# Two mixture-of-experts loops: a new order of gate, weighing and choice in group 0, and a choice split in two

**Trace summary.** One profiled execution on the slowest core, in us unless ns is written; L12 is line 12 of the kernel. 1 busy time (PEld: TensorE's weight loads), 2 busy tenths in 40 slices (PEclk: granted clock), 3 DMA queues, 4 the chain that ended last, 5 costly groups with the idle time before them and its releaser, 6 DMA issues.

```text
span 621.5 us, 10200 instructions
## 1 busy us (share of the span) xinstructions
PE 561.3 (90%) x3448; PEld 289.5 (47%) x3448; DVE 406.1 (65%) x1179; ACT 310.3 (50%) x559; POOL 280.8 (45%) x372
## 2 busy tenths in 40 slices
PE   7889696699989989999999999999899999997883
PEld 6576433583323323333334659934233333467641
DVE  5744679576878976776777656575498443447566
ACT  4325764527534344354354646475455555336484
POOL 5600623244434455599598500462244424436253
PEclk9998898579999989999999998999999999999896
DMA  4730000033434432443440100041472230000001
GB/s 124 127 60 2 2 0 1 1 69 98 111 72 101 103 76 69 103 102 69 97 106 1 34 1 1 2 117 31 100 150 61 70 75 16 1 2 1 2 2 69
DMA packets 33044, 34.61 MB, mean 56 GB/s; under 512 B 11304, under 2 KB 20544, under 8 KB 32928
## 3 DMA queue, kind: packets, MB, share of 16 engines
q1 hardware_dynamic: 32992, 33.95, 24.5%
HBM read 32.50 MB, written 1.44 MB: 55 GB/s over the span
## 4 chain that ended last, share of the span: by engine, by line
PE 49%; DVE 7%; POOL 4%; issue 2%; ACT 1%; DVEq 0%; POOLq 0%
PE ps L2716 9%; PE ps L2706 9%; PE ps L1995 5%; PE ps L1987 4%; PE ps L2061 4%; PE ps L2837 3%; PE ps L2431 3%; PE ps L3147 2%; POOL out_acc L1584 1%; PE ps L2377 1%; PE ps L2407 1%; PE ps L2421 1%; DVE ST L489 1%; PE ps L3158 1%; POOL dw_out L1697 1%
## 5 line engine op out<-in xcount | busy, mean ns | idle before, releaser
L1584 POOL TENSOR_TENSOR out_acc<-out_acc,tok_tmp 128x512 f32<-128x512 f32 x88 | 113.3, 1287 | 144.5 <-DVE tok_tmp L2584 73.1
L1914 ACT ACTIVATE act_pair<-ps 128x1024 f32<-128x1024 f32 x64 | 65.5, 1024 | 106.0 <-PE ps L1987 106.0
L1987 PE MATMUL ps<-tokP,w_raw 64*128 64x512 f32 x256 | 69.3, 618 | 1.6 <-DVE XIN L1414 1.3
L1995 PE MATMUL ps<-tokP,w_raw 64*128 64x512 f32 x256 | 64.3, 615 | 1.2 <-DVE hid_four L1805 1.2
L2706 PE MATMUL ps<-tokP,w 64*128 64x512 f32 x256 | 63.9, 616 | 0.4 <-ACT hid_four L2650 0.4
L1811 DVE TENSOR_TENSOR tok_tmp<-ps,disp_all 128x512 f32<-128x512 f32 x60 | 41.1, 688 | 30.0 <-PE ps L2061 22.7
L2650 ACT ACTIVATE hid_four<-ps,b 128x1024 f32<-128x1024 f32 x32 | 34.0, 1110 | 29.5 <-PE ps L2706 29.5
L2584 DVE SCALAR_TENSOR_TENSOR tok_tmp<-ps,b,disp_all 128x512 f32<-128x512 f32 x28 | 21.0, 750 | 40.6 <-PE ps L2716 36.9
L509 POOL TENSOR_TENSOR nmean<-mean2x,neghalf 128x8 f32<-128x8 f32 x21 | 5.1, 245 | 90.8 <-DVE var L496 90.8
L1805 DVE TENSOR_TENSOR tok_split<-act_pair,ps 128x1024 f32<-128x1024 f32 x32 | 38.9, 1214 | 10.2 <-ACT act_pair L1914 4.2
L2650 ACT ACTIVATE tok_split<-ps,b 128x1024 f32<-128x1024 f32 x32 | 33.9, 1110 | 23.2 <-PE ps L2706 23.2
(11 more groups left out here) (462 smaller groups left out, 1055.4 us busy)
## 6 DMA issues: line engine op xcount, KB each, us to landing
disp_all<-disp_dram SPq DMA_DIRECT2D x44, 512.0 KB, 6.5
w_raw<-in_L_ffn_w SPq DMA_DIRECT2D x4, 512.0 KB, 9.1
disp_all<-disp_dram SPq DMA_DIRECT2D x4, 384.0 KB, 5.5
XIN<-in_x SPq DMA_DIRECT2D x4, 256.0 KB, 3.6
w_raw<-in_L_ffn_W SPq DMA_DIRECT2D x2, 512.0 KB, 6.1
out<-XIN SPq DMA_DIRECT2D x4, 256.0 KB, 2.2
fc_raw<-in_L_conv_upfc_w SPq DMA_DIRECT2D x1, 512.0 KB, 5.0
w<-in_L_ffn_w SPq DMA_DIRECT2D x1, 512.0 KB, 9.6
```

Source lines behind the costliest of these rows:

```text
L1584: pool.tensor_tensor(out_acc[i % 2][:, :], out_acc[i % 2][:, :], weighed[p % 2], ALU.add).then_inc(mm["acc"].sem, 1)
L1914: act.activation(act_pair[n % 2][:, :], ps[:, 0:2, :].rearrange("p r s -> p (r s)"), ACT.Silu).then_inc(mm["act"].sem, 1)
L1987: last = pe.matmul(ps[:, r, :], w12_raw[half(r), 0, e, :], tokP[half(r), i * CHUNK:(i + 1) * CHUNK], start=True, stop=True)
L1995: last = pe.matmul(ps[:, h2_bank(n) + r, :], w12_raw[half(r), 1, e, :], tokP[half(r), i * CHUNK:(i + 1) * CHUNK], start=True, stop=True)
```

**Starting point.**

| what | value |
|---|---|
| time, median of 3 runs | 625.46 us (624.61 to 626.58) |
| profiled execution, its own time | 623.37 us |
| its span | 621.5 us |
| TensorE busy | 561.3 us (90%) |
| VectorE busy | 406.1 us (65%) |
| ScalarE busy | 310.3 us (50%) |
| GpSimd busy | 280.8 us (45%) |
| granted TensorE clock, mean | 0.951 |

**Task.**

```python
# second feed-forward block: 16 experts, hidden size 128
logits = jnp.einsum('bsd,de->bse', x, gate_w) + gate_b
top_probs, top_idx = jax.lax.top_k(jax.nn.softmax(logits, axis=-1), 2)
top_probs = top_probs / jnp.sum(top_probs, axis=-1, keepdims=True)
dispatch = jnp.sum(jax.nn.one_hot(top_idx, n_experts) * top_probs[..., None], axis=-2)
hidden = jax.nn.silu(jnp.einsum('bsd,edh->bseh', x, w1)) * jnp.einsum('bsd,edh->bseh', x, w2)
expert_out = jnp.einsum('bseh,eho->bseo', hidden, w3)
return jnp.einsum('bseo,bse->bso', expert_out, dispatch)
# third feed-forward block: 8 experts, hidden size 256, the two best of softmax(xt @ Wr + br)
h = jax.nn.gelu(jnp.einsum('end,edh->enh', xe, W1) + b1[:, None, :], approximate=False)
y = jnp.einsum('enh,ehd->end', h, W2) + b2[:, None, :]
out = (weights[:, :, None] * sel).sum(axis=1)
```

**Change tried.** In group 0 of e1, VectorE weighs one earlier expert ahead of each gate and puts two or three steps of group 1's choice behind it; normalisation, transposed tokens and logits move up; the choice of group 1 is transposed at expert 9, and that of groups 2 and 3 at expert 14 of group 1 instead of expert 10. In e2 the choice of groups 1 to 3 becomes one for group 1 and one for groups 2 and 3, the latter transposed in group 1.

```diff
@@ -1781,14 +1781,13 @@
             act.activation(w1_6[:, f, :], w1_raw[:, f, :], ACT.Copy, scale=lng[:, f:f + 1]).then_inc(prep["scaled"].sem, 1)
         E1_PAIRED = 10
-        E1_CHOICE_AT = {(0, 12): 1, (1, 10): 2}
+        E1_CHOICE_AT = (1, 14)
         def h2_bank(n):
             return 6 if n >= E1_PAIRED and n % 2 else 2
-        E1_FIRST_OUT = {1: (0,), 2: (1,), 6: (2, 3), 7: (4, 5), 8: (6,), 9: (7,)}
-        E1_FIRST_W = {6: (0, 1), 7: (2, 3), 8: (4, 5), 9: (6,)}
+        E1_FIRST_OUT = {1: 0, 2: 1, 4: 2, 5: 3, 6: 4, 7: 5, 8: 6, 9: 7}
         def e1_vector(dve):
@@ -1823,15 +1822,14 @@
                 gate(0, 1)
                 e1_bn(dve, 3)
                 for e in range(2, E1_PAIRED):
-                    for x in E1_FIRST_W.get(e, ()):
-                        weigh(0, x)
+                    if e >= 4:
+                        weigh(0, e - 4)
                     gate(0, e)
-                    for step in {5: (0, 1, 2), 6: (3, 4), 7: (5, 6), 8: (7, 8)}.get(e, ()):
+                    for step in {4: (0, 1), 5: (2, 3, 4), 6: (5, 6, 7), 7: (8, 9, 10), 8: (11, 12, 13)}.get(e, ()):
                         choose(dve, ch1, 1, step)
+                choose(dve, ch1, 2, 0)
+                weigh(0, E1_PAIRED - 4)
                 weigh(0, E1_PAIRED - 3)
-                choose(dve, ch1, 2, 0)
-                for step in (9, 10):
-                    choose(dve, ch1, 1, step)
             def paired(i, e, prev):
@@ -1840,11 +1838,13 @@
                 gate(i, e)
                 if prev is None:
                     if e == E1_PAIRED:
-                        choose(dve, ch1, 1, 11)
+                        choose(dve, ch1, 2, 1)
                         weigh(i, e - 2)
+                    else:
+                        choose(dve, ch1, 2, 3 if e == 12 else 5)
                 else:
                     if prev == 0:
-                        for step in {0: (1, 2), 2: (5, 6), 8: (9, 10)}.get(e, ()):
+                        for step in {0: (7,), 2: (9,), 8: (11,), 12: (13,)}.get(e, ()):
                             choose(dve, ch1, 2, step)
                     for step in {4: (0, 1, 2, 3), 6: (0, 1, 2, 3)}.get(e, ()):
                         chunk_stats(dve, 2 * prev + (e == 6), X, m["d_var"], step)
@@ -1854,16 +1854,14 @@
                     weigh(prev, E1 - 1)
                 gate(i, e + 1)
                 if prev is None:
-                    if e == E1_PAIRED:
-                        for step in (12, 13):
-                            choose(dve, ch1, 1, step)
+                    choose(dve, ch1, 2, e - E1_PAIRED + 2)
                     for t in {12: (0, 1, 2, 3), 14: (4, 5, 6, 7, 8)}.get(e, ()):
                         dw_place(dve, t)
                 else:
                     for step in {4: (4, 5), 6: (4, 5)}.get(e, ()):
                         chunk_stats(dve, 2 * prev + (e == 6), X, m["d_var"], step)
                     if prev == 0:
-                        for step in {0: (3, 4), 2: (7, 8), 8: (11, 12, 13)}.get(e, ()):
+                        for step in {0: (8,), 2: (10,), 8: (12,)}.get(e, ()):
                             choose(dve, ch1, 2, step)
                     if prev == 0 and e == 10:
                         prep_gates(dve)
@@ -1915,26 +1913,22 @@
                     if prev is None:
                         if e == 1:
                             choice_scalar(act, ch1, 0)
-                            norm(1, low)
                         if e == 2:
                             choice_move(act, ch1, 0, 7)
-                            norm(1, high)
-                        if e in (3, 5, 8):
-                            tokens({3: 1, 5: 2, 8: 3}[e])
-                        if e in (3, 4):
-                            norm(2, low if e == 3 else high)
-                        if e in (6, 7):
-                            norm(3, low if e == 6 else high)
+                        if e in (3, 5, 7):
+                            tokens((e - 1) // 2)
+                        if e in (0, 1, 2, 3, 4, 6):
+                            norm(*{0: (1, low), 1: (1, high), 2: (2, low), 3: (2, high), 4: (3, low), 6: (3, high)}[e])
+                        if e == 7:
+                            choice_scalar(act, ch1, 1)
                         if e == 9:
-                            choice_scalar(act, ch1, 1)
-                        if e == 12:
-                            choice_move(act, ch1, 1, 5)
+                            choice_move(act, ch1, 1, 7)
                         if e >= E1 - E2:
                             prep_scalar(act, e - (E1 - E2))
                         continue
-                    if prev == 0 and e == 4:
+                    if prev == 0 and e == 2:
                         choice_scalar(act, ch1, 2)
-                    if prev == 0 and e == 10:
+                    if (i, e) == E1_CHOICE_AT:
                         choice_move(act, ch1, 2, 5)
                     if e in (9, 11):
                         chunk_norm(act, 2 * prev + (e == 11), m["d_rstd"], m["d_u"])
@@ -2007,22 +2001,23 @@
                         pe.wait_ge(*m["x3"](G))
                     if e == 2:
                         choice_transpose(pe, ch1, 0, 7)
-                    if e in (3, 5, 8):
-                        tr({3: 1, 5: 2, 8: 3}[e])
-                    if e in (4, 6, 9):
-                        logits({4: 1, 6: 2, 9: 3}[e])
+                    if e in (3, 5, 7):
+                        tr((e - 1) // 2)
+                    if e in (4, 6, 8):
+                        logits(e // 2 - 1)
+                    if e == 9:
+                        pe.wait_ge(*mm["ft"](G))
+                        choice_transpose(pe, ch1, 1, 7)
                     second(0, e)
-                    for x in E1_FIRST_OUT.get(e, ()):
-                        e1_outp(pe, 0, x)
-                pe.wait_ge(*mm["lg_in"](3))
+                    if e in E1_FIRST_OUT:
+                        e1_outp(pe, 0, E1_FIRST_OUT[e])
             def paired(i, e, prev):
                 first(i, e)
-                if (i, e) in E1_CHOICE_AT:
-                    k = E1_CHOICE_AT[(i, e)]
+                if (i, e) == E1_CHOICE_AT:
                     pe.wait_ge(*mm["w"](2 + i * E1 + e - 2))
-                    choice_transpose(pe, ch1, k, 5)
+                    choice_transpose(pe, ch1, 2, 5)
                 if prev is not None and e == 4:
                     pe.wait_ge(*mm["w"](2 + i * E1 + 2))
                     experts_back(pe, mm, E1, prev, bank=5)
@@ -2030,12 +2025,15 @@
                     pe.wait_ge(*mm["w"](2 + i * E1 + 10))
                     d_tr(pe, prev)
                 second(i, e)
+                if prev is None and e == E1_PAIRED:
+                    pe.wait_ge(*mm["lg_in"](3))
+                    pe.wait_ge(*mm["dt"](2))
                 second(i, e + 1)
                 first(i, e + 1)
                 if prev is None and e == E1_PAIRED:
                     e1_outp(pe, i, e - 2)
-                if (i, e) in E1_CHOICE_AT:
-                    pe.wait_ge(*mm["dt"](E1_CHOICE_AT[(i, e)] + 1))
+                if (i, e) == E1_CHOICE_AT:
+                    pe.wait_ge(*mm["dt"](3))
                 if prev is not None and e == 4:
                     pe.wait_ge(*mm["ta"](prev + 2))
                 if prev is not None and e == 12:
@@ -2484,11 +2482,11 @@
         retire(e1)
         U2 = 2 * E2
-        e2 = signals((G, "var rstd xu once fs lg_ps ft_ps ft"), (2, "second tanh top dt_ps dt lg_in"), (2 + G * U2, "act"), (G * U2, "h_ps"),
+        e2 = signals((G, "var rstd xu once fs lg_ps ft_ps ft"), (3, "second tanh top dt_ps dt lg_in"), (2 + G * U2, "act"), (G * U2, "h_ps"),
                      (2 + G * E2, "o_ps w"), (1 + G * (E2 - 1), "acc"), (1 + G, "t_ps ta"))
         e2["o_ps"].lead = 2
         disp_six = disp_dram[1].rearrange("(g a) e s -> g (a e s)", a=2)
-        ch2 = Choice(e2, [TG, NT], E2, disp_six, s_stored[1], b_gw_6[:, :], r8[4])
+        ch2 = Choice(e2, [TG, 2 * TG, NT], E2, disp_six, s_stored[1], b_gw_6[:, :], r8[4])
         def e2_sync(sp):
@@ -2532,7 +2530,7 @@
             wv = cw_q[:, :].rearrange("o (c t) -> o t c", t=9)
             if u == 1:
                 pe.wait_ge(*m["d_cw"](1))
-                pe.wait_ge(*e2["lg_in"](2))
+                pe.wait_ge(*e2["lg_in"](3))
                 for t in range(8):
                     last = pe.matmul(ps[0:C, 6, t * C:(t + 1) * C], wv[:, t, :], ident[0:C, 0:C], is_transpose=True)
                 last.then_inc(m["q_wps"].sem, 1)
@@ -2603,18 +2601,17 @@
                     if prev is None:
                         if e == 1:
                             e2_front(dve, 3)
-                        if e == 3:
-                            scales(1, G)
+                            scales(1, 2)
                         if e == 4:
-                            for step in range(5):
-                                choose(dve, ch2, 1, step)
-                        if e == 5:
```

(36 more changed lines are left out.)

**Forecast.** TensorE was taken to set the pace, almost without a gap through both expert loops, so only its waits and the clock lost by waiting could be won: 6.1 - 0.6 + 2.1 = 7.6 us, about 618 us, range 615 to 622 us.

**Effect.** Faster: a run takes 1.5% less time than it did.

The kernel after took 616.06 us (median of 4 runs, 614.06 to 618.80) against 625.73 us for the kernel before in the same comparison: a ratio of 0.9845 (95% interval 0.9818 to 0.9873), 9.7 us less. The profiled execution of after took 615.75 us, with a span of 613.9 us against 621.5 us.

The account below looks back on a forecast made before the run.

Parts of the forecast that it names:

- Three waits of the first loop go (0.81, 1.30 and 2.37 us): First loop: TensorE's waits at group 2's logits (0.81 us), expert 10 (1.30) and the transposition for groups 2 and 3 (2.37) vanish.
- The clock lost behind the longest wait (1.65 us) goes with it: First loop, behind the 2.37 us wait: eight matmuls take 3.53 us instead of 1.88 at a lower clock; 1.65 us removed.
- The transposition for group 1 waits as before (1.31 us): First loop, expert 9: the choice's last steps stand directly behind expert 8's gate, so about 1.31 us of wait is kept.
- 0.6 us of new waits: First loop: weighing expert 1 moves up to when its rows land, part of a 15.65 us load; estimated cost 0.6 us.
- Nothing else in group 0: First loop, group 0: beyond the listed waits and the 0.6 us of new waits, the sum held no term.
- The second loop gains its wait, 2.1 us: Second loop: splitting the later groups' transposition, with groups 2 and 3 moved into the next group, removes its 2.13 us wait.
- GpSimd's additions in the later groups shift along and hold nothing back: Later groups: GpSimd's chain of additions is close behind TensorE but shifts with it; no cost was counted.
- The way to slower: Early weighing and expert 9's transposition each stall 2.37 + 1.65 us, group 2's rows land 2 us late: 628 us; slower 0.05.

**Why the prediction was right in sum, and where its steps missed.**

The forecast was 618 us, 7.6 us less than before, within 615 to 622 us; 616.06 us was measured, 9.7 us less. The main cause is the one it named: TensorE, busy 90% of the span, waited in both loops for VectorE's choice of experts, and the change has the choice ready, or nearly so, when TensorE comes to transpose it. The largest piece is the transposition for groups 2 and 3 in the first loop. With that transposition alone put back to expert 10, and its last steps late, the kernel took 621.53 us; with the same order on TensorE but the steps made early, 617.21 us. In the traces of these two the late steps lose 3.75 us between the first expert and expert 12 of group 1 (92.63 us against 88.88), of which 2.08 us are the wait and 1.39 us the slower clock behind it: eight matmuls took 3.38 us instead of 1.99. What the kernel with the late steps keeps over before, 3.7 us by the ratio (1.6 to 5.7), is about what the traces give the rest of the change, 2.3 us in group 0 of the first loop and 2.0 us in the second.

Point by point (the gate is VectorE's product of an expert's first two products, the weighing its product of an expert's output with the token's weights):

- *Three waits of the first loop go (0.81, 1.30 and 2.37 us).* Right: all three are gone. The change of the first loop alone took 619.39 us, a gain of 6.4 us (4.3 to 8.4) where 5.5 us were forecast (6.1 less the 0.6 below).
- *The clock lost behind the longest wait (1.65 us) goes with it.* Right, and shown by the two kernels that differ only in when VectorE makes the last steps: granted clock 0.79 from 219 to 227 us with the wait, 1.00 without it. The 1.65 us set 3.53 us against the 1.88 us of eight matmuls that follow others of their kind; behind a transposition eight take 1.99 us. But the four behind them were slow too: from the start of the eight to the end of the four it was 4.47 us before and is 2.78 us after, so 1.69 us went. The Trainium skill, "TensorE: Matmul & The Clock Gate", "Part 1: The HAM clock gate", tells of two clock levels, set by how busy the engine has been; by that rule a wait can cost more than its length, and the traces agree in this.
- *The transposition for group 1 waits as before (1.31 us).* Missed in size. The reason was sound, since the last steps still stand directly behind the gate of expert 8, but the wait is 0.61 us. Before, one of those steps took 1.07 us instead of 0.29 (at 180.94 us, beside an addition of GpSimd), and this 0.8 us was part of the 1.31; after, none of them is stretched. VectorE and GpSimd before, then VectorE after:

```profile
180.94 1.07 DVE L1447 TENSOR_TENSOR XIN<-XIN,r 128x128 f32<-128x128 f32 x1
...
179.17 2.69 POOL L1584 TENSOR_TENSOR out_acc<-out_acc,tok_tmp 128x512 f32<-128x512 f32 x2 [4.63 <-DVE tok_tmp L1811]
```

```profile
170.32 0.29 DVE L1447 TENSOR_TENSOR XIN<-XIN,r 128x128 f32<-128x128 f32 x1
```

- *0.6 us of new waits, because the weighing of expert 1 moves up to its rows' landing.* Missed: VectorE sat idle 0.19 us before that weighing, and TensorE did not wait for it. The 0.6 us was an estimate without a row behind it; the 15.65 us quoted for the load were six loads in a row, up to the end of the view. Timeline of VectorE after the change:

```profile
154.95 0.69 DVE L1810 TENSOR_TENSOR tok_tmp<-ps,disp_all 128x512 f32<-128x512 f32 x1 [0.19 <-DVE r L1421]
```

- *Nothing else in group 0 (the sum has no other term for it).* Missed: 0.5 us are lost there. Before, two experts had no output product behind their second product and the two next had two each; now each has one. From the start of the second product to the next expert's first, experts 4 to 7 took 0.97 + 0.97 + 2.93 + 2.88 = 7.75 us before and 4 x 2.07 = 8.28 us after. Timeline of TensorE before, experts 4 and 6:

```profile
151.30 1.13 PE L1995 MATMUL ps<-tokP,w_raw 64*128 64x512 f32 x4
152.27 1.02 PE L1987 MATMUL ps<-tokP,w_raw 64*128 64x512 f32 x4
...
157.59 1.13 PE L1995 MATMUL ps<-tokP,w_raw 64*128 64x512 f32 x4
158.65 1.94 PE L2061 MATMUL ps<-tok_split,w 128*64 128x512 f32 x8
160.52 1.13 PE L1987 MATMUL ps<-tokP,w_raw 64*128 64x512 f32 x4
```

  and after, expert 4:

```profile
151.78 1.13 PE L1989 MATMUL ps<-tokP,w_raw 64*128 64x512 f32 x4
152.84 1.08 PE L2059 MATMUL ps<-tok_split,w 128*64 128x512 f32 x4
153.85 1.13 PE L1981 MATMUL ps<-tokP,w_raw 64*128 64x512 f32 x4
```

  With two more changes between 64-row and 128-row matmuls and back the four experts take 0.53 us longer, 0.27 us for each there and back. This is read from the two traces; no kernel was run for it alone.
- *The second loop gains its wait, 2.1 us.* Right: the change of the second loop alone took 623.30 us, 2.3 us (1.3 to 3.4) less. Short in one thing: this wait, too, can lower the clock. It did not in the profile of before (2.13 us of wait, granted clock 1.00), but with the first loop changed alone a wait of 2.12 us was followed by 1.63 us of slower matmuls, so in such a run the change of the second loop would be worth 2.1 + 1.6 = 3.7 us (an estimate from these two rows). How often that happens over many runs was not measured.
- *GpSimd's additions in the later groups shift along and hold nothing back.* Right: the lead of 5.89 us at the first expert of group 2 (243.33 against 237.44) is still 5.90 us at the first product of the second loop.
- *The way to slower: the early weighing and the transposition at expert 9 each stall some 4 us, and the rows of group 2 land 2 us late.* None of it came: the two waits are the 0.19 and 0.61 us above, and VectorE sat idle 0.26 us before the first weighing of group 2 while TensorE kept its lead.

Summed by marks in the traces, TensorE gained 2.3 us in group 0 (1.5 forecast), 4.1 us at the choice of groups 2 and 3 (4.0 forecast) and 2.0 us in the second loop (2.1 forecast): 8.4 us where 7.6 were forecast. The 2.3 us of group 0 are 0.81 + 1.30 of the waits, 0.70 of the wait that shrank, less 0.53 lost to the other order of the products; no kernel was run for group 0 alone. That its forecast is off by 0.8 us only is partly luck: the 0.53 us lost offset part of the 0.70 us and of the 0.6 us of new waits that did not come. The measured 9.7 us have an interval of 7.9 to 11.4 us, which holds the 8.4 us and leaves the 7.6 us forecast just outside. What lies between 8.4 and 9.7 us is not settled. The two profiled executions are 7.6 us apart (623.37 against 615.75 us), and the one of before ran 2.4 us under its kernel's median. The last stage alone, at a granted clock of 0.69 instead of 0.74 from 560 to 580 us, moved the end by about 1.5 us between two kernels that ran level until the end of the second loop, and the clock behind the second loop's wait moved it by 1.6 us.

**What to carry to other kernels.**

When one engine is busy nine tenths of the time, list its few remaining waits, see which step on which engine ends each, and move that step ahead or the use back; here such gains added up loop by loop. Price a wait of TensorE with what follows it, not by its length alone: look whether the matmuls behind it take longer than their like. A serial chain of small steps on VectorE can be spread behind the gates in ones, twos and threes, as here (no other spread was tried); what counts is that its last step is done before TensorE comes for it: with the same order on TensorE, late last steps cost 4.3 us.

**What the runs showed of the hardware that was not expected.**

- Waits of 2.1 to 2.4 us lowered TensorE's clock often, but not always: of five such waits in four profiles (2.37 and 2.13 us before, 2.12, 2.38 and 2.08 us in the experiments), four were followed by slower matmuls, costing 1.4 to 1.7 us; the one of 2.13 us was not, though in that loop TensorE had done the same work ahead of it as ahead of the one of 2.12 us.
- Changing between matmuls of 64 rows and of 128 rows seems to have a price: by the two traces 0.27 us for each there and back, in batches of four. The Trainium skill, "TensorEngine Tiling (Array Packing)", "Key Properties", says that a change of the tiling mode drains TensorE; the trace agrees in direction, but no run here shows that this is the reason.
- A small VectorE step can take about four times as long beside an addition of GpSimd: before the change, the step of group 1's choice that takes 0.28 us after it took 1.28 us at 163.99 us, beside two additions of 2.70 us together. It ended at 165.27 us, they at 165.13 us; the step of 1.07 us at 180.94 us, too, ended about 0.15 us behind an addition. In the new order no step of group 1's choice takes over 0.29 us. Part of the 2.13 us wait in the second loop may be of this kind: in the choice that TensorE awaited there, one step took 1.33 us (others of its shape take 0.36) and one 1.08 us, beside additions from 432.16 to 433.49 us and from 435.75 to 437.01 us. No run moved the additions alone. Timeline of VectorE in the first loop before and after, then in the second loop before:

```profile
163.99 1.28 DVE L1429 TENSOR_TENSOR XIN<-XIN,r 128x128 f32<-128x128 f32 x1
```

```profile
162.00 0.28 DVE L1429 TENSOR_TENSOR XIN<-XIN,r 128x128 f32<-128x128 f32 x1
```

```profile
432.38 1.33 DVE L1431 SCALAR_TENSOR_TENSOR XIN<-XIN 128x192 f32<-128x192 f32 x1
...
435.97 1.08 DVE L1443 TENSOR_SCALAR r<-r 128x24 f32<-128x24 f32 x1
```
